# Three shared-expert output tiles moved ahead of the token search, and six smaller moves in the head of the routed experts

**Profiler page.** The page is one execution under the profiler, slowest core; times in us unless marked ns, Lnnn a source line. Parts: engine busy times, 40 slices in busy tenths (PEclk is TensorE's granted clock), DMA queues, the critical chain, the costliest instruction groups (busy, mean ns, idle before and its releaser), DMA issues.

```text
span 792.4 us, 12761 instructions
## 1 busy us (share of the span) xinstructions
PE 724.9 (91%) x4355; PEld 582.6 (74%) x4355; DVE 615.8 (78%) x1035; ACT 328.1 (41%) x903; POOL 292.8 (37%) x290
## 2 busy tenths in 40 slices
PE   2989999999999999999999999999998896899970
PEld 2867888888788878887887888788877665655530
DVE  6889876977888598869877886888698769677755
ACT  2634434342444244333434432543334533277740
POOL 3674234322533162334325231623332323256540
PEclk9999999999999999999999999999999999899995
DMA  9121020102100110201021002102007540434428
GB/s 357 58 83 51 1 80 11 43 1 80 53 0 7 72 53 0 79 0 53 0 79 53 0 0 79 53 0 43 1 0 278 214 179 13 174 108 135 135 95 318
DMA packets 20970, 60.22 MB, mean 76 GB/s; under 512 B 5139, under 2 KB 5267, under 8 KB 18502
## 3 DMA queue, kind: packets, MB, share of 16 engines
q1 hardware_dynamic: 16582, 47.17, 16.5%
q0 software_dynamic: 3200, 10.49, 4.1%
q10 hardware_dynamic: 1152, 2.10, 0.7%
HBM read 50.31 MB, written 9.44 MB: 75 GB/s over the span
## 4 chain that ended last, share of the span: by engine, by line
PE 68%; DVE 20%; ACT 3%; issue 3%; POOL 2%; DMA 2%; DVEq 0%; ACTq 0%; POOLq 0%
PE bank_ps L571 17%; PE bank_ps L573 16%; PE bank_ps L572 16%; PE bank_ps L836 5%; PE bank_ps L675 4%; PE bank_ps L683 3%; ACT sb_probs L979 3%; PE bank_ps L861 2%; DVE sb_probs L1391 2%; DVE sb_capped L1370 2%; DVE sb_rope_b L1362 2%; DVE sb_rope_b L1361 2%; DVE sb_rope_a L1360 2%; DVE sb_neg_max L1375 1%; PE bank_ps L817 1%
## 5 line engine op out<-in xcount | busy, mean ns | idle before, releaser
L979 ACT ACTIVATE sb_probs<-sb_capped,sb_neg_max 128x128 f32<-128x128 f32 x256 | 99.8, 391 | 94.0 <-DVE sb_neg_max L1375 94.0
L1161 POOL TENSOR_TENSOR sb_q_t<-sb_rope_a,sb_rope_b 128x512 f32<-128x512 f32 x64 | 82.6, 1290 | 114.2 <-DVE sb_rope_b L1362 114.2
L571 PE MATMUL bank_ps<-sb_act_hi,sb_wq_lo 128*128 128x512 f32 x256 | 103.7, 405 | 0.6 <-DVE sb_rope_b L1362 0.6
L571 PE MATMUL bank_ps<-sb_wo_hi,sb_o_lo 128*128 128x512 f32 x256 | 101.7, 397 | 2.3 <-DVE sb_o_lo L1403 2.2
L573 PE MATMUL bank_ps<-sb_act_hi,sb_wq_hi 128*128 128x512 f32 x256 | 100.4, 392 | 0.0
L573 PE MATMUL bank_ps<-sb_wo_hi,sb_o_hi 128*128 128x512 f32 x256 | 99.9, 390 | 0.0
L572 PE MATMUL bank_ps<-sb_act_lo,sb_wq_hi 128*128 128x512 f32 x256 | 99.8, 390 | 0.0
L572 PE MATMUL bank_ps<-sb_wo_lo,sb_o_hi 128*128 128x512 f32 x256 | 99.8, 390 | 0.0
L987 ACT CAST sb_o_hi<-bank_ps 128x512 fp32r<-128x512 f32 x64 | 37.5, 586 | 116.7 <-PE bank_ps L573 116.6
L1128 POOL TENSOR_TENSOR sb_wq_lo<-sb_wq_raw,sb_wq_hi 128x512 fp32r<-128x512 f32 x32 | 41.3, 1290 | 101.9 <-ACT sb_wq_hi L910 101.9
L972 ACT CAST sb_probs_hi<-bank_ps 128x512 fp32r<-128x512 f32 x64 | 37.6, 587 | 98.2 <-PE bank_ps L683 98.2
(11 more groups left out here) (240 smaller groups left out, 1642.1 us busy)
## 6 DMA issues: line engine op xcount, KB each, us to landing
sb_wq_raw<-wq SPq DMA_DIRECT2D x8, 1024.0 KB, 4.8
sb_wo_raw<-wo SPq DMA_DIRECT2D x8, 1024.0 KB, 4.8
sb_res<-w SPq DMA_DIRECT2D x16, 512.0 KB, 6.5
sb_wkv_raw<-wkv SPq DMA_DIRECT2D x8, 512.0 KB, 5.6
sb_res<-w SPq DMA_DIRECT2D x16, 256.0 KB, 7.1
sb_acc<-x SPq DMA_DIRECT2D x2, 1024.0 KB, 9.1
rows_scratch<-sb_q_t SPq DMA_DIRECT2D x8, 256.0 KB, 4.5
sb_gather_y<-y_scratch SPq DMA_DIRECT2D x8, 256.0 KB, 6.5
```

Source lines behind the costliest of these rows:

```text
L571: pe.matmul(out_ap, st_lo, mv_hi, start=first, stop=False)
L979: ins = nc.scalar.activation(probs[:, s % 2, j, :], capped[:, s % 2, j, :], ACT.Exp, bias=neg_max[:, s % 2, j:j + 1], scale=1.0, accum_out ...
L1161: nc.gpsimd.tensor_tensor(dst, rope_a[:, part, :], rope_b[:, part, :], ALU.add).then_inc(roped, 1)
```

**Starting point.**

| what | before |
|---|---|
| median of three runs | 792.27 us |
| time of the profiled execution | 794.21 us |
| its span in the profile | 792.4 us |
| PE, DVE, ACT, POOL busy over the span | 91%, 78%, 41%, 37% |
| 650 to 661 us: busy PE, DVE, ACT, POOL | 9.10, 8.53, 4.96, 1.28 us |
| 661 to 669 us: busy PE, DVE, ACT, POOL | 4.14, 7.49, 3.88, 2.70 us |
| 669 to 675 us: busy PE, DVE, ACT, POOL | 5.65, 5.83, 1.24, 3.94 us |
| 675 to 680 us: DMA | busy share 0.98, 388 GB/s |
| 680 to 688.6 us: busy PE, DVE, ACT, POOL | 5.57, 4.63, 3.23, 0.00 us |
| routed loop, 693.6 to 767 us: busy PE | 73.37 of 73.40 us |

**Computes.**

```python
x = x + xattn(layernorm(x), ctx, ...)               # 8 groups of 4 heads
xt = layernorm(x).reshape(1024, 512)
logits = xt @ router_w + router_b                   # 16 experts
scores = softmax(logits) + router_bias
...                                                 # best 2 of 4 groups of experts kept
_, idx = top_k(masked, 2)
gate = zeros(1024, 16).at[rows, idx].add(scores at idx)
for each expert: y += gate[:, e] * ((silu(xt @ w1 + b1) * (xt @ w2 + b2)) @ w3 + b3)
z = (silu(xt @ sw1 + sb1) * (xt @ sw2 + sb2)) @ sw3 + sb3   # shared expert, inner width 256
return x + y + z
```

**Modification.**

- PE: the six products of an output tile (`shared_main`) and its seventh (`shared_gates`) are split. Tile 0's six stand before the counting products, those of tiles 1 and 2 after the last inner product; the seventh of tiles 0 to 2 and the whole of tile 3 stand after the token search, tiles 4 to 7 after the first turn of gathered rows, as before. The tiles' banks are laid out anew, and the token search uses bank 7.
- The logits of each half are turned by themselves, with the turn of the routed biases between the two.
- ACT calculates one exponential of a constant column right after its copy of the biases, and makes a third copy of the gates, from which POOL subtracts the high half; DVE did that from the bank.
- The product of block and tile number in the token table goes from POOL to DVE, ahead of the place table.
- DVE makes `shared_h(0, 1)` before it waits for the tokens.
- The last three experts' weights: expert 15 is loaded once the shared weights are split, 13 after the last inner product, 14 after the last split of the inner results; before, all three came after the latter.

```diff
         def out_bank(b):
-            return bank[(4, 5, 2, 3)[b % 4]]
+            return bank[(6, 4, 5, 2, 3, 6, 4, 5)[b]]
 # SyncE
+            sp.wait_ge(ew_split, 4)
+            sp.wait_ge(ew3_split, 2)
+            load_res(NE - 1)
             sp.wait_ge(h2_ready, 4)
+            load_res(NE - 3)
             sp.wait_ge(h_split, 4)
-            for e in range(NEXT_RES, NE):
-                load_res(e)
+            load_res(NE - 2)
 # TensorE
-            def shared_out(b):
+            def shared_main(b):
                 h = b // TPH
                 if b == 0:
                     pe.wait_ge(ew3_split, 2)
-                    pe.wait_ge(gates_split, 2)
-                if b == 2:
+                    pe.wait_ge(logits_read, 1)
+                if b in (1, 2):
+                    pe.wait_ge(gates_hi_done, 3 * b)
+                if b == 3:
                     pe.wait_ge(h_done, 4)
                 if b % TPH == 0:
                     pe.wait_ge(h_split, 2 * h + 2)
-                if b >= 4:
-                    pe.wait_ge(y_added, b - 3)
+                if b >= 5:
+                    pe.wait_ge(y_added, b - 4)
                 for part in range(2):
                     product(...)
+            def shared_gates(b):
                 if b == 0:
+                    pe.wait_ge(gates_split, 2)
                     pe.wait_ge(b3_split_done, 1)
                 pe.matmul(..., start=False, stop=True).then_inc(y_ready, 1)
 ...
-            turn_logits()
+            turn_logits(0)
             pe.wait_ge(bias12_loaded, 16)
 ...
+            turn_logits(1)
             shared_inner(0, 1, 0)
             shared_inner(0, 1, 1)
             shared_inner(1, 1, 0)
+            shared_main(0)
             pe.wait_ge(b12_split, 1)
             pe.wait_ge(both_ready, 1)
 ...
             shared_inner(1, 1, 1)
+            for b in (1, 2):
+                shared_main(b)
 ...
             ins.then_inc(tokens_found, 1)
-            for b in range(TPH):
-                shared_out(b)
+            for b in range(3):
+                shared_gates(b)
+            shared_main(3)
+            shared_gates(3)
 # routed_inner
                 if i < 2:
-                    pe.wait_ge(y_added, B - 1 + i)
+                    pe.wait_ge(y_added, TPH + i)
 # routed_turn_h
+                if i < 2:
+                    pe.wait_ge(y_added, B - 1 + i)
 ...
             routed_turn(0)
             for b in range(TPH, B):
-                shared_out(b)
+                shared_main(b)
+                shared_gates(b)
 # ScalarE
             nc.scalar.copy(b12[0:NE, :], bank[7][0:NE, 0:2 * P]).then_inc(b12_hi_done, 1)
+            nc.scalar.activation(tmp8[:, 0:1], own_row[:, :], ACT.Exp)
             act.wait_ge(route_max, 1)
 ...
                     nc.scalar.copy(gates_t[h][first:first + NE + 1, :], ...).then_inc(gates_hi_done, 1)
+                nc.scalar.copy(gates_raw[:, half(h)], bank[4 + h][0:NE + 1, :]).then_inc(gates_hi_done, 1)
 # GpSimd
-            pool.wait_ge(block_hot_ready, 1)
-            nc.gpsimd.tensor_tensor(token_of[:, :, 1, 0:NB], ..., ALU.mult).then_inc(token_b_ready, 1)
+            for h in range(2):
+                pool.wait_ge(gates_hi_done, 3 * h + 3)
+                nc.gpsimd.tensor_tensor(gates_t[h][BLOCK:BLOCK + NE + 1, :], gates_raw[:, half(h)],
+                                        gates_t[h][0:NE + 1, :].bitcast(F32), ALU.subtract).then_inc(gates_split, 1)
+                pool.wait_ge(gates_split, h + 1)
 # VectorE
-            dve.wait_ge(logits_turned, 1)
+            dve.wait_ge(logits_turned, 2)
 ...
+            dve.wait_ge(block_hot_ready, 1)
+            nc.vector.tensor_tensor(token_of[:, :, 1, 0:NB], ..., ALU.mult).then_inc(token_b_ready, 1)
             link(nc.vector.scalar_tensor_tensor(out=in_block[:, :], ...))
             nc.vector.tensor_tensor(place_hot[:, :, :], ..., ALU.is_equal).then_inc(placed, 1)
-            for h in range(2):
-                dve.wait_ge(gates_hi_done, 2 * h + 2)
-                nc.vector.tensor_tensor(gates_t[h][BLOCK:BLOCK + NE + 1, :], ..., ALU.subtract).then_inc(gates_split, 1)
+            shared_h(0, 1)
             dve.wait_ge(tokens_found, 1)
 ...
-            shared_h(0, 1)
             shared_h(1, 1)
             shared_lo(0, 1)
             shared_lo(1, 1)
```

More of the change, by code:

```diff
@@ L276, in build @@
         logits_t = at(80 * KB, "logits_t", [NE, T])
+        gates_raw = at(80 * KB, "gates_raw", [NE + 1, T])
         RES = 2 * C * P + E
@@ L638, in shared_out @@
                     pe.wait_ge(h_split, 2 * h + 2)
-                if b >= 4:
-                    pe.wait_ge(y_added, b - 3)
-                dst = out_bank(b)[:, :]
+                if b >= 5:
+                    pe.wait_ge(y_added, b - 4)
                 for part in range(2):
-                    product(dst, h_hi[h][:, part, tile_cols(b % TPH)], h_lo[h][:, part, tile_cols(b % TPH)],
+                    product(out_bank(b)[:, :], h_hi[h][:, part, tile_cols(b % TPH)], h_lo[h][:, part, tile_cols(b % TPH)],
                             ew3_hi[part][:, :], ew3_lo[part][:, :], part == 0, False)
+            def shared_gates(b):
                 if b == 0:
+                    pe.wait_ge(gates_split, 2)
                     pe.wait_ge(b3_split_done, 1)
-                pe.matmul(dst, gates_t[h][:, tile_cols(b % TPH)], b3_split[0:BLOCKS, :], start=False, stop=True).then_inc(y_ready, 1)
+                pe.matmul(out_bank(b)[:, :], gates_t[b // TPH][:, tile_cols(b % TPH)], b3_split[0:BLOCKS, :],
+                          start=False, stop=True).then_inc(y_ready, 1)
             def router(h):
@@ L655, in router, with turn_logits @@
                 ins.then_inc(logits_ready, 1)
-            def turn_logits():
-                pe.wait_ge(logits_copied, 2)
-                for b in range(B):
+            def turn_logits(h):
+                pe.wait_ge(logits_copied, h + 1)
+                for b in range(h * TPH, (h + 1) * TPH):
                     ins = pe.transpose(bank[6][:, b * NE:(b + 1) * NE], logits_t[:, tile_cols(b)], ident[0:NE, 0:NE])
@@ L799, in _ @@
             for n in range(TOP * B):
-                ins = pe.matmul(bank[6][:, 0:3 * NB].rearrange("p (a i) -> p a i", a=3), place_hot[:, n, :],
+                ins = pe.matmul(bank[7][:, 0:3 * NB].rearrange("p (a i) -> p a i", a=3), place_hot[:, n, :],
                                 token_of[:, n, :, 0:NB], start=n == 0, stop=n == TOP * B - 1)
             ins.then_inc(tokens_found, 1)
-            for b in range(TPH):
-                shared_out(b)
+            for b in range(3):
+                shared_gates(b)
+            shared_main(3)
+            shared_gates(3)
             def part(x):
@@ L1265, in _ @@
             pool.wait_ge(b3_split_done, 1)
-            pool.wait_ge(block_hot_ready, 1)
-            nc.gpsimd.tensor_tensor(token_of[:, :, 1, 0:NB], block_hot[:, :, 0:NB],
-                                    tile_no[:, :, :].rearrange("p k b -> p (k b)").unsqueeze(2).to_broadcast([P, TOP * B, NB]),
-                                    ALU.mult).then_inc(token_b_ready, 1)
+            for h in range(2):
[3 more added lines that the diff above has]
+                pool.wait_ge(gates_split, h + 1)
             def fetch_rows(i):
@@ L1560, in _ @@
                                     ALU.is_equal).then_inc(block_hot_ready, 1)
+            dve.wait_ge(block_hot_ready, 1)
+            nc.vector.tensor_tensor(token_of[:, :, 1, 0:NB], block_hot[:, :, 0:NB],
+                                    tile_no[:, :, :].rearrange("p k b -> p (k b)").unsqueeze(2).to_broadcast([P, TOP * B, NB]),
+                                    ALU.mult).then_inc(token_b_ready, 1)
             link(nc.vector.scalar_tensor_tensor(out=in_block[:, :], in0=block_of[:, :], scalar=-float(P), in1=slots[:, :],
@@ L1564, in _ @@
                                     place_row[:, :].unsqueeze(1).to_broadcast([P, TOP * B, P]), ALU.is_equal).then_inc(placed, 1)
-            for h in range(2):
-                dve.wait_ge(gates_hi_done, 2 * h + 2)
-                nc.vector.tensor_tensor(gates_t[h][BLOCK:BLOCK + NE + 1, :], bank[4 + h][0:NE + 1, :],
-                                        gates_t[h][0:NE + 1, :].bitcast(F32), ALU.subtract).then_inc(gates_split, 1)
+            shared_h(0, 1)
             dve.wait_ge(tokens_found, 1)
-            link(nc.vector.tensor_copy(token_p[:, 0:NB], bank[6][:, 0:NB]))
-            nc.vector.scalar_tensor_tensor(out=token_i[:, 0:NB], in0=bank[6][:, NB:2 * NB], scalar=float(P), in1=token_p[:, 0:NB],
+            link(nc.vector.tensor_copy(token_p[:, 0:NB], bank[7][:, 0:NB]))
+            nc.vector.scalar_tensor_tensor(out=token_i[:, 0:NB], in0=bank[7][:, NB:2 * NB], scalar=float(P), in1=token_p[:, 0:NB],
                                            op0=ALU.mult, op1=ALU.add).then_inc(tokens_ready, 1)
-            shared_h(0, 1)
             shared_h(1, 1)
@@ L1586, in _ @@
                 shared_added(b)
```

(4 more changed lines are left out.)

**Outcome.** Slower: a run takes 0.52% more time than it did.

The changed kernel takes 797.12 us (median of 20 runs, 793.7 to 799.82); the kernel before takes 792.69 us in as many runs (791.36 to 796.4). The ratio is 1.0052, with a 95% interval of 1.0042 to 1.0062: the change costs about 4.1 us by the ratio (0.0052 x 792.69) and 4.4 us by the medians. The profiled execution of the changed kernel took 796.08 us with a span of 794.3 us, 1.9 us over the span of before.

What follows compares the result with a forecast made beforehand. A chain of DVE was taken to bound the head up to the token search, then PE's output tiles. Tokens come 1.3 us later, yet the routed loop starts about 1.4 us earlier: 790.9 us, range 788.6 to 793.0 us.

Steps and rivals of the forecast that it cites:

- The table load and the turned logits bring 0.8 us: Ahead of the tokens: table load beside DVE's maximum and the earlier turn of the logits take 0.8 us off the chain.
- Counting 1.4 us later: Tile 0's six products, 0.23 us each, wait for DVE's low half ahead of the counts, which start at 662.96 us.
- Tokens 1.3 us later: DVE's place table ends last, at 670.5 us: 1.4 us for the counts plus 0.5 us for the moved product.
- Behind the tokens 2.7 us are won: PE has ten products left instead of 28; first turn waits for gathered rows until 676.5 us, loop starts 1.4 us earlier.
- The way to the other side that was named: PE idles some 2 us before the gathered rows' turn, clock falls, four tiles take 3 us more: 793.9 us.
- The experts' weights no longer matter: The experts' weights land earlier and no longer matter; no size given.

**Why the prediction was wrong.**

The forecast was 790.9 us, 1.4 us faster than a kernel before of 792.27 us; the changed kernel takes 797.12 us, about 4.1 us slower. The main cause is that PE's first six products of output tile 0 stand ahead of the counting products and need an operand that VectorE makes only after the choice of experts: with these products moved behind the counting, and nothing else changed, the kernel took 793.53 us against 793.42 us of the kernel before on the same chip, and the loss was gone. With the products left in place and the operand made ahead of the choice of experts, the time was 1.0010 times that of the kernel before (0.9996 to 1.0024). A second cost, POOL's split of the gates beside VectorE's chain, is told below.

- *The table load and the turned logits bring 0.8 us: 0.5 us came.* The load starts 0.89 us earlier, and the choice of experts is done at 660.90 instead of 661.43 us, 0.53 us earlier (660.61 + 0.29; 661.14 + 0.29). A part is lost on one operation of VectorE that takes 1.26 us beside POOL's split of the biases, where another took 0.98 us before; 0.29 us is the time of one that runs alone.
- *Counting 1.4 us later: the mechanism was right, the size was half.* It started 3.1 us later (664.68 against 661.57 us). The step of 0.23 us for each of tile 0's products was taken from a stretch at the full clock. Ahead of them PE stood idle for 3.16 us, the granted clock fell to 0.52, the level of 1.2 GHz, and the six products took 2.70 instead of 1.4 us. These 1.3 us are most of the miss; the rest is that they started at 661.98 us, 0.4 us later than the sum had it. With PE kept busy by twelve added products in that idle time they took 1.45 us, and the counting came 1.1 us earlier.
- *Tokens 1.3 us later: wrong, this is the step that failed.* It was 5.2 us (674.46 against 669.25 us): two terms of its sum were too small, the counting above and VectorE's two operations behind it. Besides the counting, the sum priced the moved token product at 0.5 us and the place table at its old 2.29 us; they took 1.47 and 3.27 us. The diff also moves the split of the gates to POOL, where it lay beside these two, and the sum gave that no price: about 2 us. With that split cut from 512 to 8 columns, its low half left out for the rest, they took 0.49 and 2.29 us, the tokens came 2.1 us earlier, and the kernel 1.0013 times the time of the kernel before instead of 1.0052 times.
- *Behind the tokens 2.7 us are won: wrong as well.* The sum let the turn of gathered rows come 6 us after the token search, and the loop 10.7 us after the turn. (By its own figures the turn came 1.6 us earlier, 678.08 - 676.5, where it counted 1.4 us for the loop.) The turn came after 6.92 us, as the gather was issued 0.86 us after the token numbers were there (0.30 us before) and took 4.96 us. PE waited 3.26 us for the rows, the clock was 0.50 from 682 to 685 us, and from turn to loop it took 12.21 us, against 10.56 us before. Search to loop came to 19.13 us, against 19.39 us before.
- *The way to the other side that was named*, an idle PE and a fallen clock ahead of that turn, did occur, but at 1.65 us (12.21 - 10.56) instead of 3 us, and it was not what decided: the larger costs lay ahead of the tokens.
- *The experts' weights no longer matter:* the trace agrees; ScalarE's copies, which wait for them, start at 683.56 instead of 685.38 us, and the loop waits for VectorE's last additions and copy as before.

The two costs don't add: 4.5 us came back with the products behind the counting, 3.1 us with the short split, and 5.4 us with both, since then the three tiles that stand before the token search keep PE busy until 669.45 us, 2.1 us after the place table is done.

What stays open: the profiled executions differ by 1.9 us in span and the medians by more than twice that: the profiled execution of before lies 1.5 us above its median, that of the changed kernel 1.0 us below. The profiles differ in the start of the routed loop: its first two blocks are 5.33 us apart in the profile of before, at the low clock, and 3.27 us after, at the full clock. That is 2.1 of the 3.1 us by which the changed kernel's profile is shorter from the loop's start on. In the other profiles they are 3.27 to 5.33 us apart. How often each occurs in runs without a profile can't be read from single profiles. Why the gather is issued 0.56 us later was not tried.

**What to carry to other kernels.**

Work put into an engine's gap ahead of a product that the critical chain waits for is free only if its last operand is there when the gap begins; follow that operand to its place in the other engine's program, and price the work at both levels of the clock, as idle time before it can leave the lower one. When work goes to another engine, look which operations of the chain will lie beside it. And before counting work taken from behind a wait as won, look what the wait ends with then: here PE waited for the gather instead, and came out of it at half the clock.

**What the runs showed of the hardware.**

Some operations of VectorE that start beside one of POOL end only behind it, by their usual time less some 0.14 us, however small they are: 16 elements a partition took 1.19 instead of 0.17 us beside a split of 1.29 us, the block table 1.54 instead of 0.49 us beside one of 1.28 us, and the place table 3.27 instead of 2.29 us beside one of 1.31 us. Not all do: VectorE's additions of the output tiles, which read one of their two operands from PSUM, took 0.68 us beside two casts of POOL, as without them. It goes the other way too: POOL's operation of 8 columns, elsewhere 0.19 us, took 1.57 us when it started inside the place table, and ended 0.06 us after it. In the kernel before, POOL's token product took 2.85 us and ended 0.59 us after the place table, which fits the same wait; its time alone is in no run.

The Trainium skill, page "SBUF — State Buffer", section "Who interferes with whom", describes an exclusive port pair that VectorE and GpSimd share: a VectorE instruction with two SBUF inputs contends with a GpSimd instruction that reads SBUF. Of VectorE's two-port modes it says "Whoever issues first gets the shared pair for the whole instruction". The traces agree in both orders, with the numbers above.

PE's granted clock is not told by the length of the idle time ahead. It stayed at 1.00 behind 2.48 us ahead of the counting in the kernel before, and fell behind 2.30 us at the same place with tile 0 behind the counting and the split cut to 8 columns (0.61 from 661 to 664 us), behind 3.16 us in the changed kernel (0.52), and behind 2.60 us ahead of the token search with the low half made ahead of the choice of experts (0.50 from 673 to 676 us). Ahead of the routed loop PE stood idle for 3.07 us both before and after the change, and went on at 0.50 before and at 1.00 after.
